# Row sums of tiles (6,4), (7,5) and (7,6) from a second, natural load on ScalarE

### Which function is being tuned?

```python
# layer 0
adj_hat = adj + eye
d_inv_sqrt = 1.0 / sqrt(sum(adj_hat, axis=1))
out = relu((adj_hat * d_inv_sqrt[:, None] * d_inv_sqrt[None, :]) @ (x @ W0) + b)
x = layernorm(x + out)
# layer 1
support = x @ W1
out = pair_norm(relu(support + adj @ support + x @ Wself))
x = layernorm(x + out)
```

### Which lines change?

Three tiles left of the diagonal, (6,4), (7,5) and (7,6), lose their column sums on TensorE. They are loaded a second time, in natural layout, and summed on ScalarE: two chunks in each of the stages 4 and 5, four in stage 6 and four in stage 7. The transposed load and the product stay. From row 4 on, all natural chunks go to ScalarE; before, three chunks of row 4, two of row 5 and one of row 6 went to VectorE. `rsum` has one area for each row instead of two in turn. GpSimd's loads of x into the same memory wait for the last degree too.

```diff
+    TWICE = {4: [(6, 4, 0), (6, 4, 1)], 5: [(6, 4, 2), (6, 4, 3)],
+             6: [(7, 5, q) for q in range(Q)], 7: [(7, 6, q) for q in range(Q)]}
+    twice = sorted({(i, c) for blocks in TWICE.values() for i, c, _ in blocks})
+    spot_of = {(i, c): i - [c2 for i2, c2 in twice if i2 == i].index(c) for i, c in twice}
+    first_spot = [k + 1 - sum(1 for i, _ in twice if i == k) for k in range(NB)]
...
-                sums.append(Chunk("sum", k, c, q, act=(q % 2 == 0 if k == 0 else (2 * c + q) % 4 != 3), stage=u))
+                sums.append(Chunk("sum", k, c, q, act=(q % 2 == 0 if k == 0 else (2 * c + q) % 4 != 3 or k >= NB // 2),
+                                  spot=c, stage=u))
+        sums += [Chunk("sum", i, c, q, act=True, spot=spot_of[i, c], stage=u) for i, c, q in TWICE.get(k, ())]
...
-                products.append(Chunk("mul", i, by, q, layers=(L0,), visit=v, cached=(i == by), summed=(i > by),
+                products.append(Chunk("mul", i, by, q, layers=(L0,), visit=v, cached=(i == by), summed=(i > by and (i, by) not in twice),
...
-        rsum = [s1[:, 2 * BLK + r * NB * BG:2 * BLK + (r + 1) * NB * BG] for r in range(2)]
+        rsum = [s1[:, 2 * BLK + k * NB * BG:2 * BLK + (k + 1) * NB * BG] for k in range(NB)]
...
             pool.wait_ge(sums_closed, NB)
+            pool.wait_ge(deg_ready, NU)
...
-                    g = chunk.col * BG + chunk.q * JB + j
+                    g = chunk.spot * BG + chunk.q * JB + j
...
-                if k < NB - 1:
+                if first_spot[k] < NB:
...
-                    V.tensor_reduce(own[:, at], rsum[k % 2][:, (k + 1) * BG:].rearrange("p (c g) -> p g c", g=BG)[:, at],
+                    V.tensor_reduce(own[:, at], rsum[k][:, first_spot[k] * BG:].rearrange("p (c g) -> p g c", g=BG)[:, at],
```

More of the change, by code:

```diff
@@ L18 @@
     act: bool = False
+    spot: int = -1
     summed: bool = False
@@ L562, in sum_rows @@
                 for j in range(JB):
-                    g = chunk.col * BG + chunk.q * JB + j
+                    g = chunk.spot * BG + chunk.q * JB + j
                     ins = S.activation(slice_of(chunk, j), slice_of(chunk, j), ACT.Copy,
-                                       accum_out=rsum[chunk.row % 2][:, g:g + 1])
+                                       accum_out=rsum[chunk.row][:, g:g + 1])
                 ins.then_inc(act_summed, 1)
@@ L730, in sum_rows @@
                 dve.wait_ge(*landed(chunk))
-                g = chunk.col * BG + chunk.q * JB
-                V.tensor_reduce(rsum[chunk.row % 2][:, g:g + JB],
+                g = chunk.spot * BG + chunk.q * JB
+                V.tensor_reduce(rsum[chunk.row][:, g:g + JB],
                                 raw[chunk.buf].rearrange("p (g j) -> p g j", g=JB),
```

### What did one profiled run look like?

The page is one execution under the profiler, slowest core; times in us unless marked ns, Lnnn a source line. Parts: engine busy times, 40 slices in busy tenths (PEclk is TensorE's granted clock), DMA queues, the critical chain, the costliest instruction groups (busy, mean ns, idle before and its releaser), DMA issues.

```text
span 1889.8 us, 20584 instructions
## 1 busy us (share of the span) xinstructions
PE 1752.6 (93%) x7682; PEld 1418.1 (75%) x7682; DVE 1488.8 (79%) x1985; ACT 1205.6 (64%) x1640; POOL 21.3 (1%) x42
## 2 busy tenths in 40 slices
PE   2879998987999999989999999999989999999993
PEld 1657886865887888767788888888868888877872
DVE  4889788767878789986777575575589999999997
ACT  4576685784757556654554554455468888888875
POOL 0000000000000000100000000000000000000001
PEclk7899999998999999999999999999999999999995
DMA  9999999899898686954544445555589999999943
GB/s 398 421 421 421 417 400 422 337 392 394 348 402 345 234 356 244 358 197 148 174 163 189 167 175 197 182 178 189 191 304 385 385 388 386 386 379 366 386 193 89
DMA packets 87459, 572.03 MB, mean 303 GB/s; under 512 B 8960, under 2 KB 17152, under 8 KB 19264
## 3 DMA queue, kind: packets, MB, share of 16 engines
q1 hardware_dynamic: 84928, 562.07, 75.8%
q0 software_dynamic: 2432, 8.65, 1.4%
HBM read 566.49 MB, written 4.19 MB: 302 GB/s over the span
## 4 chain that ended last, share of the span: by engine, by line
PE 74%; DVE 14%; DMA 6%; ACT 4%; issue 2%; SPq 0%; ACTq 0%; DVEq 0%
PE acc L1043 18%; PE acc L1045 18%; PE acc L1049 18%; DMA raw<-in_adjT 4%; PE pC L1025 4%; PE pD L1025 4%; DVE raw_low L726 4%; DMA s<-in_adjN 2%; ACT hi L558 2%; DVE o_low L726 1%; DVE s L732 1%; DVE zr_low L726 1%; DVE ux L805 1%; PE pA L1043 1%; PE pB L1045 1%
## 5 line engine op out<-in xcount | busy, mean ns | idle before, releaser
L1043 PE MATMUL acc<-hi,rhi 128*128 128x512 f32 x1792 | 726.3, 405 | 76.3 <-DVE raw_low L726 25.0
L726 DVE TENSOR_TENSOR raw_low<-raw,hi 128x1024 fp32r<-128x1024 f32 x576 | 684.3, 1220 | 84.4 <-ACT hi L558 79.8
L558 ACT ACTIVATE hi<-raw 128x1024 fp32r<-128x1024 f32 x576 | 593.7, 1055 | 195.3 <-DMA raw<-in_adjT 68.3
L1049 PE MATMUL acc<-hi,rlo 128*128 128x512 f32 x1792 | 559.9, 394 | 0.0
L1045 PE MATMUL acc<-raw_low,rhi 128*128 128x512 f32 x1348 | 530.7, 394 | 0.0
L1043 PEld LDWEIGHTS acc<-hi,rhi 128*128 128x128 f32 x1792 | 341.7, 191 | 173.4 <-DVE raw_low L726 35.0
L1049 PEld LDWEIGHTS acc<-hi,rlo 128*128 128x128 f32 x1792 | 341.2, 190 | 73.7
L1045 PEld LDWEIGHTS acc<-raw_low,rhi 128*128 128x128 f32 x1348 | 256.2, 190 | 54.9 <-issue 3.6
L726 DVE TENSOR_TENSOR zr_low<-zr,hi 128x1024 fp32r<-128x1024 f32 x148 | 177.6, 1221 | 30.4 <-ACT hi L558 27.9
L558 ACT ACTIVATE hi<-zr 128x1024 fp32r<-128x1024 f32 x148 | 155.2, 1059 | 58.4 <-PE pD L1025 24.0
L725 DVE TENSOR_TENSOR rlo<-zr,rhi 128x256 fp32r<-128x256 f32 x123 | 52.0, 423 | 177.5 <-ACT hi L558 177.5
(11 more groups left out here) (187 smaller groups left out, 1813.9 us busy)
## 6 DMA issues: line engine op xcount, KB each, us to landing
raw<-in_adjT SPq DMA_DIRECT2D x288, 1024.0 KB, 5.1
zr<-in_adjT SPq DMA_DIRECT2D x74, 1024.0 KB, 5.4
raw<-in_adjN SPq DMA_DIRECT2D x67, 1024.0 KB, 13.8
o<-in_adjT SPq DMA_DIRECT2D x32, 1024.0 KB, 11.0
s<-in_adjT SPq DMA_DIRECT2D x26, 1024.0 KB, 16.6
zr<-in_adjN SPq DMA_DIRECT2D x23, 1024.0 KB, 11.7
s<-in_adjN SPq DMA_DIRECT2D x22, 1024.0 KB, 12.4
s<-in_xT POOLq DMA_DIRECT2D x8, 512.0 KB, 7.0
```

Source lines behind the costliest of these rows:

```text
L558: S.activation(hi[n % DEEP][:, :], slice_of(chunk, j), ACT.Copy).then_inc(hi_ready, 1)
L726: V.tensor_sub(low_of(chunk, j), slice_of(chunk, j), hi[n % DEEP][:, :].bitcast(f32)).then_inc(slice_split, 1)
L1043: T.matmul(banks[h][:, :], a, hi[n % DEEP][:, part], start=opens, stop=False, skip_group_check=True)
L1049: last = T.matmul(banks[h][:, :], b, hi[n % DEEP][:, part], start=False, stop=end, skip_group_check=True)
```

### How long did it take before?

| | |
|---|---|
| median of 3 runs | 1891.78 us (1887.06 to 1892.68) |
| the profiled execution | 1891.55 us, its span 1889.8 us |
| TensorE matmul busy | 1752.6 us (93%), 7682 matmuls |
| VectorE busy | 1488.8 us (79%) |
| ScalarE busy | 1205.6 us (64%) |
| read from HBM | 566.49 MB, mean 302 GB/s over the span |

### What happened to the run time?

Change in run time: -0.25%.

The change makes the kernel faster by a quarter of a per cent: 1885.6 us (1881.24 to 1888.35, 16 runs) against 1890.28 us (1887.06 to 1892.68, 16 runs), a ratio of 0.9975 with a 95% interval of 0.9967 to 0.9983. That is 4.7 us, where 12 were forecast. The profiled execution has a span of 1883.6 us against 1889.8.

What follows compares the result with a forecast made beforehand. From 470 to 765 us TensorE was taken as the limit on average, VectorE close behind in the last part. Gains of 5, 4 and 3 us, 12 in all, carried to the end gave 1880 us, range 1869 to 1891.

Steps and rivals of the forecast that it cites:

- not 21: Phase 1, tiles (6,4), (7,5), (7,6): 96 selection matmuls removed from TensorE cost 21.3 us, not all of which comes out.
- The price of a matmul: TensorE in phase 1: one matmul costs 0.222 us, from 70.00 us for 316; about 7.1 us in each part.
- gains of 5 and 4 us: Parts of phase 1 from 562 and 636 us: counted gains of 5 us and 4 us.
- the mechanism was the one named: Rows 7 and 6, natural chunk beside each product chunk: TensorE wants 2.7 us a chunk, ScalarE's four passes 4.2 us.
- an assumption that buffers hide half: Twice four such chunks lose up to 6 us each time, of which buffers hide about half.
- in the last part VectorE alone wants 53 us, so 59 can fall by at most 6 and likely by 3: Last part of phase 1, from 706 us: VectorE, busy 53.22 of 59 us, limits the gain; 3 us counted.
- Nothing after phase 1 changes: After phase 1: no change, so the 12 us gained in phase 1 carries to the kernel's end.
- the strongest way to a slower kernel: Queues at 0.94 and 0.87: added loads delay product loads, ScalarE starves TensorE; 1900 us if fully exposed; slower: chance 0.08.
- 13 us freed on VectorE: Phase 1, mostly before 636 us: six natural chunks leave VectorE at 2.20 us each, 13 us.

### Why was the prediction wrong?

The forecast was 1880 us, a gain of 12, with a range of 1869 to 1891. The kernel took 1885.6 us, a gain of 4.7. The direction and the range held, the size did not. Below, stage k runs from the operand product of row k-1 to that of row k, read from one trace for each kernel, and the start of phase 2 is what follows, up to a mark 64 us further on.

**The main cause.** The 96 removed matmuls are worth 14.8 us over these stretches, not 21, because those of tile (7,6) were never on the path: VectorE sets the pace there. The work added for all three tiles then takes 10.7 us of that back, most of it by ScalarE's passes over the added chunks: the kernel with the passes but without the loads already lost 9.1. The medians say the same with more scatter. With the matmuls removed and nothing added the kernel took 1873.1 us, 16.4 under the kernel before. With the passes put back but no loads it took 1885.2, with the loads put back but passes of 8 columns 1878.1.

**The price of a matmul was right.** The forecast took 0.222 us each, 7.1 us a tile. With the matmuls removed and nothing added the stages of (6,4) and (7,5) shrank by 7.4 and 7.3 us. The Trainium skill, page "TensorE: Matmul & The Clock Gate", section "Wait — 56ns, not 53.3ns?", puts back-to-back matmuls of 512 columns at 215.7 ns at the upper clock; the trace has 0.22 to 0.23 us, 3 to 7% more.

**The sizes in stages 5 and 6 were right.** The forecast counted gains of 5 and 4 us. Measured: 5.3 us (74.5 to 69.2) and 3.8 us (69.3 to 65.5). For stage 6 the mechanism was the one named: where a natural chunk stands beside each product chunk, ScalarE takes 4.45 us a chunk and TensorE 2.7. The passes cost 3.5 us there; the forecast took 3, by an assumption that buffers hide half. For stage 5 it named no loss that makes 5 out of 7.1, so that figure was luck in part; the passes cost 2.2 us.

**The step that failed: "in the last part VectorE alone wants 53 us, so 59 can fall by at most 6 and likely by 3".** The last part lost 2.2 us instead. The 59 us were two regimes averaged. While (7,6) is multiplied VectorE is busy 40.73 of 41 us, since it also adds up the diagonal tile there, seven additions of about 1.2 us; its idle time lies elsewhere, around the turning and the operand product, where it is busy 12.5 of the other 18 us. With all 32 matmuls of (7,6) gone and nothing added, stage 7 took 56.5 us, against 56.6 before. The term should have been 0, and the added chunks made it -2.2: they kept VectorE, which has no gap behind it, waiting for ScalarE for 2.1 us, as ScalarE first had three added chunks to pass over. With the loads but short passes it was kept waiting about as long, since ScalarE then waited for landings. With tile (7,6) left as it was, and only (6,4) and (7,5) changed, the kernel took 1882.0 us, and both losses from stage 7 on were gone (3.8 us by the stretches). So this third of the change costs time. The Trainium skill, page "Perfetto Trace Analysis", section "Optimization Strategy", says that the most-contended engine can change over time and that gaps are to be sought within the regime of interest; by that rule the trace agrees, for a window of 41 us showed what one of 59 hid.

**Two terms were missing.** Stage 4 was counted as unchanged and lost 1.1 us, in every kernel that has the two added chunks there. "Nothing after phase 1 changes" was wrong in its effect: the start of phase 2 lost 1.6 us. There TensorE's granted clock is at its lower level (1.2 GHz) for some 3 us in every kernel. In the kernel before that falls where TensorE waits for VectorE and costs nothing; in the kernels that load the four added chunks of (7,6) it falls about 15 us later in the same order of work, where twelve matmuls take 4.43 us in place of 2.82. The sum of the five terms is 5.3 + 3.8 - 2.2 - 1.1 - 1.6 = 4.2 us; the medians differ by 4.7.

**The queues.** The forecast said that they just hold the 12 MB, with little reserve, and named their delay as the strongest way to a slower kernel. The share rose to 0.99 in stage 5, and the loads alone cost nothing in stages 5 and 6. What they cost lies in stage 4, stage 7 and the start of phase 2, and in the first two the passes alone cost the same.

**The move of six natural chunks from VectorE to ScalarE** was counted as 13 us freed on VectorE. It is worth nothing: the move alone took 1890.4 us against 1890.1, and the change without it 1885.1.

What stays open: the 1.1 us of stage 4 come with the loads alone and with the passes alone, with one wait of TensorE for VectorE more (0.6 us) in all three traces; what brings it was not tried. Why the loads land late in stage 7 when the passes are short, by the queues or because buffers come free late, was not separated. That the lower clock falls later goes with the four loads in all eight traces, one for each kernel; how they bring it there was not found. That VectorE sets the pace beside (7,6) is read from its gapless window and from the stretch that did not shrink; no run took work off VectorE there.

### What carries over to other kernels?

Before counting work taken off an engine as gain, read the window of exactly that work, and see whether a second engine has no gap in it; an average over the stage hides this. Work put on an engine that is idle 31 to 41% of each stage can still cost a good part of its length (9.1 us for 25 us of passes here) where it is bunched in that engine's order ahead of what the limiting engine needs: compare microseconds per chunk on both engines, not shares. When a change applies one trick to several places, price each place by itself, as the worth here was 7.4, 7.3 and 0 us for the same 32 matmuls.

### What did the runs show of the hardware?

- Nearly full DMA queues did not slow stages 5 and 6: with the loads added and passes of 8 columns their share was 0.97 at 398 GB/s in the first 50 us of stage 5 and 0.90 at 368 GB/s in the first 47 us of stage 6, and both stages were as fast as without the loads, or faster (66.2 against 67.1 us, 62.0 against 62.0).
- An accumulating pass on ScalarE is two records, 1.04 us for 1024 columns and 0.18 us to read the sum, of which about 0.1 us overlaps the pass: a chunk of two costs 2.08 us (651.92 to 654.00), against 2.28 us for the same chunk as one reduction on VectorE.
- What a spell of the lower clock costs depends on where it falls. With the matmuls removed and nothing added TensorE is idle for 4.9 of 41 us in stage 7, after a wait of 2.85 us it runs at 1.2 GHz for a while (the window's granted clock is 0.96, against 1.00 before), and this cost nothing, as VectorE set the pace. At the start of phase 2 of the changed kernel a spell of some 3 us at 1.2 GHz, after a wait of 1.93 us, cost 1.6 us.
